# Tile loads ahead of the region fills, two early transposes, an exponential and an addition on other engines, and a new order of the result rows

### What is the reference?

```
x = x + gnn(layernorm(x), adj)      # 8 heads, scores masked by adj, softmax, @ Wo + bo
h = layernorm(x)
logits = h @ gate_w + gate_b                                # 16 experts
top_probs, top_idx = top_k(softmax(logits), 2)              # two of them for each node
top_probs = top_probs / sum(top_probs)
hidden = silu(h @ w1[e]) * (h @ w2[e])                      # 128 -> 256
out = x + sum over the two e of top_probs[e] * (hidden @ w3[e])
```

### What does the change do?

The sync engine issues 64 loads ahead of the fills. The transposes of the first two tiles, their rounding and their split move from tile steps of their own to the last attention step. The exponential of the last four graphs' gates, on ScalarE before, is taken on GpSimd as a power of e, ahead of the first tile's scatter. The addition of epsilon to the variance goes from GpSimd to VectorE, at the end of a step. And the four graphs of a chunk have their pairs of result rows side by side in `expert_rows`, 4 KB for each partition where four pieces of 1 KB lay apart.

```diff
+    LOADED_FIRST = 4 * RING
...
-            for t in range(2 * RING):
+            for t in range(LOADED_FIRST):
                 load_tile(t, t % RING, t < RING)
...
-            with sp.Fori(2 * RING, NT - RING + 1, RING) as t:
+            with sp.Fori(LOADED_FIRST, NT - RING + 1, RING) as t:
...
-            ys_v = ys[0:TOPK * TOKENS, :].rearrange("(c g p k) d -> c p g (k d)", g=CHUNK, p=P, k=TOPK)
+            ys_v = ys[0:TOPK * TOKENS, :].rearrange("(c p g k) d -> c p g (k d)", g=CHUNK, p=P, k=TOPK)
...
-            g_.iota(dest[:, :, :], [[TOPK * P, QUAD], [1, TOPK]], base=0, channel_multiplier=TOPK,
+            g_.iota(dest[:, :, :], [[TOPK, QUAD], [1, TOPK]], base=0, channel_multiplier=TOPK * QUAD,
...
-                    if live(t + APPLY):
-                        wait_apart(pool, s["mv1_done"], t + APPLY + 1)
-                    if live(t - 3):
-                        wait_apart(pool, s["mv2_done"], t - 2)
-                    g_.tensor_scalar(var_eps[:, b, :], mean_var[:, b, :, 1], EPS, None, ALU.add
-                                     ).then_inc(s["eps_done"], 1)
...
+            def last_gap_exps():
+                wait_apart(pool, s["gap_done"], G // QUAD)
+                wait_apart(pool, s["gap_den_done"], G // QUAD - 1)
+                wait_apart(pool, s["gates_done"], G // QUAD - 1)
+                g_.tensor_tensor(gap_exp[:, :], euler[:, :], gap[:, :], ALU.pow).then_inc(s["gap_exp_done"], 1)
...
             scatter_late(G - 6)
+            last_gap_exps()
             scatter_tile(0, 0)
...
+                if live(t + STATS) or live(t - 2):
+
+                    b = (k + 1) % 2
+                    if live(t + STATS):
+                        wait_apart(dve, s["mv1_done"], t + STATS + 1)
+                    if live(t - 2):
+                        wait_apart(dve, s["mv2_done"], t - 1)
+                    wait(dve, s["rstd_done"], t + STATS - 1)
+                    v.tensor_scalar(var_eps[:, b, :], mean_var[:, b, :, 1], EPS, None, ALU.add
+                                    ).then_inc(s["eps_done"], 1)
                 if static(t) and t == G:
+                    split_tile(0, 0)
+                    split_tile(1, 1)
                     scale_heads(t - 1)
...
                 if static(t) and t == G:
+                    round_tile(0, 0)
+                    round_tile(1, 1)
                     recip_out(t - 1)
...
-                if t == ROUTE_A:
-                    gap_exps(G // QUAD)
...
+                if static(t) and t == G:
+
+                    pe.wait_ge(s["table_done"], 2)
+                    load_columns(LAG)
+                    transpose_tile(0, 0, 0)
+                    transpose_tile(1, 1, 1)
```

More of the change, by code:

```diff
@@ L11 @@
+import math
 from contextlib import ExitStack
@@ L89, in graph_attention_moe @@
     ONE_BANK = 12
-    assert NT1 > 2 * RING and SNAP_STEP >= T_LOOP_END and LIST_COLUMN + 2 * NT1 <= 512 and LIST_D < ONE_BANK < TILE_LOOP
+    LOADED_FIRST = 4 * RING
+    assert NT1 > LOADED_FIRST and SNAP_STEP >= T_LOOP_END and LIST_COLUMN + 2 * NT1 <= 512 and LIST_D < ONE_BANK < TILE_LOOP
     PIECES = 64
@@ L131, in graph_attention_moe @@
         pair_of = sb("pair_of", [P, 4])
-        neg_half = sb("neg_half", [P, 2])
+        neg_half, euler = sb("neg_half", [P, 2]), sb("euler", [P, QUAD])
         expert_iota, region_base = sb("expert_iota", [P, E]), sb("region_base", [P, E])
@@ L247, in run_tiles @@
         def run_tiles(eng, tile_step, behind_tile, list_made):
-            first, last = -2, NT + 3
+            last = NT + 3
             start = TILE_LOOP
             end = start + (NT - 2 - start) // RING * RING
-            for t in range(first, start):
+            for t in range(0, start):
                 tile_step(t, t % RING)
@@ L273, in one_bank, with in_bank @@
             return static(n) and n < ONE_BANK
+        def in_bank(n, b):
+            if static(n) and n < 2:
+                return bank[n]
+            return bank[6 if one_bank(n) else 6 + b]
         def done_of_bank(n):
@@ L372, in _ @@
             g_.memset(neg_half[:, :], -0.5)
+            g_.memset(euler[:, :], math.e)
             g_.memset(one[:, :], 1.0)
@@ L639, in list_done, with split_tile @@
                 v.tensor_scalar(row_at[:, at], row_f[:, at], float(FILL_ROW), None, ALU.min).then_inc(s["table_done"], 1)
+            def split_tile(g, b):
+                dve.wait_ge(s["tile_T_hi_done"], g + 1)
+                wait(dve, s["gemm1_psum"], g - 1)
+                v.tensor_tensor(tile_T_lo[:, b, :], in_bank(g, b)[:, 0:P], tile_T_hi[:, b, :].bitcast(F32), ALU.subtract
+                                ).then_inc(s["tile_T_lo_done"], 1)
             def step(t, k):
@@ L789, in tile_step @@
                 g = t + 1
[L790 to L796, removed]
+                if not static(g) or 2 <= g < NT:
+                    split_tile(g, (k + 1) % 2)
                 if not static(t) or 0 <= t < NT:
@@ L852, in _, with round_tile @@
             a = nc.scalar
+            def round_tile(g, b):
+                act.wait_ge(s["tile_T_psum"], g + 1)
+                wait(act, s["gemm1_psum"], g - 1)
+                a.copy(tile_T_hi[:, b, :], in_bank(g, b)[:, 0:P]).then_inc(s["tile_T_hi_done"], 1)
             def gap_exps(count):
@@ L925, in tile_step @@
                 g = t + 1
[L926 to L930, removed]
+                if not static(g) or 2 <= g < NT:
+                    round_tile(g, (k + 1) % 2)
                 if not static(t) or 0 <= t < NT:
@@ L974, in list_counts, with transpose_tile @@
                 mm(qk_bank[0:E, LIST_COLUMN:LIST_COLUMN + 1], counts[0:1, :], one[0:1, :], start=True, stop=True).then_inc(s["counts_psum"], 1)
+            def transpose_tile(g, b, u):
+                pe.wait_ge(tile_loaded[u], g + (RING - u))
+                if not static(g) or g > 2:
+                    pe.wait_ge(s["tile_T_lo_done"], done_of_bank(g))
+                tr(in_bank(g, b)[:, 0:P], tile_in[:, u, 0:D], ident[:, :]).then_inc(s["tile_T_psum"], 1)
             def list_upto(n):
@@ L995, in list_table, with load_columns @@
                 last.then_inc(s["table_psum"], 1)
-            def step(t, k):
+            column_regs = [pe.alloc_register(f"columns{i}") for i in range(LAG + RING)]
+            def load_columns(t):
+                count = min(LAG + RING, NT - (t - LAG)) if static(t) else LAG + RING
+                at = slice(t - LAG, t - LAG + count) if static(t) else bass.ds(t - LAG, count)
+                pe.load(column_regs[0:count], w_at[0:1, at])
+            def step(t, k):
+                if static(t) and t == G:
[3 more added lines that the diff above has]
+                    transpose_tile(1, 1, 1)
                 def absent_edges(h):
@@ L1123, in _ @@
             run_steps(pe, step)
[L1125 to L1133, removed]
             def columns(i):
@@ L1139, in due @@
                 return not static(g) or 0 <= g < NT
+            pe.wait_ge(s["experts_loaded"], 16 * 4)
             pe.wait_ge(s["w12_lo_done"], SPLIT_STEPS)
@@ L1146, in tile_step @@
                     i = t
-                    if t == 0:
-                        load_columns(LAG)
                 elif i == LAG:
@@ L1156, in tile_step @@
                     wait(pe, s["hidden_done"], t - 1)
+                    if static(t) and t < 2:
+                        pe.wait_ge(s["tile_T_lo_done"], t + 1)
                     mm(bank[b][:, :], tile_T_hi[:, b, :], w12_hi[:, bass.ds(2 * col, UP)],
@@ L1172, in tile_step @@
                     last.then_inc(s["gemm2_psum"], 1)
[L1173 to L1178, removed]
+                if due(t + 2):
+                    transpose_tile(t + 2, k % 2, (k + 2) % RING)
                 g = t - 1
```

### What does the profiler show before the change?

How to read it: one execution, slowest core, us unless ns; L and a number is a source line. 1 busy time by engine, 2 the same in 40 slices (tenths; PEclk the granted TensorE clock), 3 DMA queues, 4 the chain that set the end, 5 groups by cost and what they waited for, 6 DMA issues and landing times.

```text
span 661.0 us, 21098 instructions
## 1 busy us (share of the span) xinstructions
PE 575.7 (87%) x4692; PEld 491.7 (74%) x4693; DVE 489.1 (74%) x1783; ACT 449.7 (68%) x1925; POOL 424.6 (64%) x656
## 2 busy tenths in 40 slices
PE   2999899999999999999999689949999999999300
PEld 2788787887887888878888468838898898898300
DVE  3789989898998989989998566626666666666284
ACT  1799788898988988989998456525565565565200
POOL 5322888887787777877887557746666666557400
PEclk9999999999999999999999799969999999999755
DMA  6994000000000000000002112333332322222299
GB/s 161 291 333 134 27 26 22 31 27 27 25 24 26 25 26 25 25 26 25 25 26 71 45 58 66 107 101 93 96 89 80 88 81 75 78 69 70 75 356 337
DMA packets 61958, 56.00 MB, mean 85 GB/s; under 512 B 8607, under 2 KB 53415, under 8 KB 61888
## 3 DMA queue, kind: packets, MB, share of 16 engines
q1 hardware_dynamic: 53184, 38.34, 20.6%
q0 software_dynamic: 8704, 16.93, 7.7%
HBM read 33.00 MB, written 23.28 MB: 85 GB/s over the span
## 4 chain that ended last, share of the span: by engine, by line
PE 68%; issue 8%; POOL 5%; ACT 5%; DMA 4%; SPq 4%; DVE 4%; POOLq 0%; ACTq 0%; DVEq 0%
PE bank L1009 12%; PE bank L1170 9%; PE bank L1017 6%; PE bank L1157 5%; PE bank L1159 5%; PE bank L1162 5%; PE bank L1185 4%; PE bank L1030 4%; PE bank L1002 3%; POOL slots L425 3%; PE bank L1178 2%; DMA w_sb<-expert_rows 2%; PE bank L1099 2%; ACT probs L867 2%; PE bank L1120 2%
## 5 line engine op out<-in xcount | busy, mean ns | idle before, releaser
L468 POOL DMA_INDIRECT expert_rows<-probs,tile_in x144 | 139.8, 971 | 84.5 <-issue 58.8
L867 ACT ACTIVATE probs<-bank,neg_max 128x128 f32<-128x128 f32 x512 | 182.4, 376 | 16.4 <-DVE neg_max L668 15.1
L425 POOL DMA_INDIRECT slots<-rows,slot x128 | 134.9, 1054 | 38.4 <-issue 38.1
L1009 PE MATMUL bank<-k_parity,q_pairs 128*128 128x256 f32 x512 | 134.0, 384 | 0.0
L801 DVE TENSOR_TENSOR q_pairs<-q_pairs,bank 128x256 f32<-128x256 f32 x144 | 60.7, 421 | 81.8 <-ACT q_pairs L935 81.5
L935 ACT ACTIVATE q_pairs<-bank 128x256 f32<-128x256 f32 x144 | 55.3, 384 | 88.4 <-PE bank L1162 88.3
L867 ACT ACTIVATION_READ_ACCUMULATOR probs<-bank,neg_max 128x1 f32 x512 | 109.0, 213 | 0.0
L1170 PEld LDWEIGHTS bank<-w_sb,probsT 128*128 128x128 f32 x576 | 86.7, 191 | 13.6 <-issue 0.7
L1009 PEld LDWEIGHTS bank<-k_parity,q_pairs 128*128 128x128 f32 x512 | 88.1, 192 | 7.3 <-issue 0.4
L668 DVE TENSOR_REDUCE neg_max<-bank 128x4 f32<-128x512 f32 x128 | 87.5, 684 | 1.1 <-PE bank L1009 1.1
L1170 PE MATMUL bank<-w_sb,probsT 128*128 x576 | 88.0, 276 | 0.1
(11 more groups left out here) (147 smaller groups left out, 1243.9 us busy)
## 6 DMA issues: line engine op xcount, KB each, us to landing
tile_in<-slots SPq DMA_DIRECT2D x144, 65.0 KB
w_sb<-expert_rows SPq DMA_DIRECT2D x16, 512.0 KB, 6.7
w_sb<-in_L_ffn_w SPq DMA_DIRECT2D x2, 2048.0 KB, 19.2
out<-x_all SPq DMA_DIRECT2D x16, 256.0 KB, 5.9
expert_rows<-probs,tile_in POOLq DMA_INDIRECT x144, 2.3
slots<-rows,slot POOLq DMA_INDIRECT x128, 2.4
slots<-fill SPq DMA_DIRECT2D x17, 65.0 KB
adj_all<-in_adj SPq DMA_DIRECT2D x1, 768.0 KB, 8.9
```

The source lines that it names most:

```text
L425: g_.indirect_dma_start(out=xs, out_offset=bass.IndirectOffsetOnAxis(ap=slot[:, at, u, c:c + 1], axis=0), in_=rows[:, ring, c, :], in_offs ...
L468: g_.indirect_dma_start(out=ys, out_offset=bass.IndirectOffsetOnAxis(ap=tile_in[:, u, D + 1:D + 2].bitcast(I32), axis=0), in_=tile_out[:, ...
L867: ex = a.activation(probs[:, k % 2, head, :], score_bank[2 * (k % 2) + h][:, i * P:(i + 1) * P], ACT.Exp, bias=neg_max[:, k % 2, head:head ...
L1009: last = mm(at[:, 2 * j * P:2 * (j + 1) * P], q_pairs[:, k % 2, 2 * h + j, :], k_parity[:, k % 2, :, :].rearrange("p a n -> p (a n)"), sta ...
```

### How fast was the old version?

| | before |
|---|---|
| median of 3 runs (663.53 to 668.36) | 667.4 us |
| profiled execution | 662.77 us, span 661.0 us |
| TensorE, VectorE, ScalarE, GpSimd busy | 87%, 74%, 68%, 64% |
| TensorE busy in 50 to 350 us (attention) | 97 to 99% |
| in 350 to 400 us (the stage border) | 41.08 of 50 us, granted clock 0.93 |
| in 430 to 440 us | 0.82 of 10 us, granted clock 0.63 |
| in 450 to 600 us (tiles) | 9.0 to 10.0 of 10 us |
| in 625 to 645 us (the results) | 0; DMA share 1.10, 357 GB/s |
| DMA queue q1 (sync engine) | 53184 packets, 38.34 MB, 20.6% of 16 engines' span |
| DMA queue q0 (GpSimd) | 8704 packets, 16.93 MB, 7.7% |

### What did the forecast say?

TensorE was taken to bound nearly everything ahead of the last 40 us, the DMA engines the tail. Fills 5.5, transposes 3, exponential 2, less 1, tail 2.5 summed to 12 us, so 655.5 us, range 648 to 663.

### Faster or slower?

The edit saved 2.6% of the run time.

The changed kernel takes 649.25 us (median of 4 runs, 648.24 to 649.96) against 665.74 before (4 runs, 663.53 to 668.36): ratio 0.9742, 95% interval 0.9712 to 0.9773, so 2.3 to 2.9% faster. The profiled execution took 648.24 us, its span 646.5 us, 14.5 us less than the span before.

A forecast was written before the change was run, and what follows sets the result against it.

The forecast's parts named there:

- The term of the fills: TensorE's 9.2 us wait for one tile: a stall of 3 to 4.5 us stays, gain 5 to 6 us.
- the lead of the loads at tile 63: Loads ahead of the fills: about 0.2 us a tile won from nearly nothing at tile 27, so 7 to 8.5 us.
- Stage border: Early transposes save about 3 us, dropping ScalarE's table loads 2 to 2.5, less 1 to 2 that GpSimd may take back.
- taking the exponential off ScalarE: At the stage border: two table loads of 1.27 us go, worth 2 to 2.5 us.
- The first step: At the stage border: early transposes save about 3 us of the 4.6 us wait for tile_T_lo.
- the toll: At the stage border: GpSimd, without a break from 397 to 430 us, may take back 1 to 2 us as waits for tiles.
- The tail: DMA engines full at the end: fewer packets save up to 4 us, of which VectorE lets through about 2.5.
- Epsilon: Moving the addition lightens GpSimd, which TensorE doesn't wait for: worth nothing.
- The rival: Epsilon's waits hold VectorE 0.2 us in 64 attention steps, fills' stall stays: 675 us; slower by over 1% given 0.06.

### Why was the prediction right, and which terms were mis-sized?

The forecast was 655.5 us within 648 to 663; the kernel took 649.25. Direction, range and main mechanism held, and the gain was 16.5 us where 12 were summed. The terms were less good than the total. In the trace of the changed kernel, 14.5 us shorter, the fills gave 9.0 us where 5.5 were forecast, the stage border 2.7 where 4 were, the end of the program 1.4 where 2.5 were, and the attention stage 1.0 where nothing was (0.5 more came between tile 64 and the last tile). The misses partly offset each other, which is luck.

**Main cause: the place of the fills.** Before, the sync engine wrote sixteen fills (tiles of zero rows behind the experts' regions) after the load of tile 31, and TensorE stood 9.2 us for tile 32. With 64 loads ahead of them the fills still hold the loads up for 13.8 us, but TensorE waits only 1.9 us, because loaded tiles are in store. This edit alone took the kernel before from 665.8 to 653.8 us (ratio 0.9826, 0.9779 to 0.9872); taken back out of the whole change it leaves 660.3 us (0.9894), so it is worth 10 to 12 of the 16.5 us (0.9894 less 0.9742, times 666, is 10.1; 665.8 less 653.8 is 12.0). In the traces it is 9.0 to 9.2 us net, by what tile 64 gains over tile 30.

**The term of the fills was too small.** A gain of 5 to 6 us was predicted, with a wait of 3 to 4.5 us left. The step that was mis-sized is the lead of the loads at tile 63 (the time that a loaded tile lies ready before TensorE reads it), put at 7 to 8.5 us: next to nothing at tile 27, growing by 0.2 us a tile, with the last tile's 8.7 us as a guide. The start was right. In the chain of the changed kernel that load lands as TensorE comes to read it:

```profile
415.68 3.17 DMA tile_in<-slots
...
418.90 0.33 PE bank L1008
```

Load 63 was issued at 462.20 and read at 474.41; with 1.85 us of landing, as the next load has it, the lead is 10.4 us. Two things made it larger. From tile 27 to tile 63 TensorE took 1.54 us a tile ((474.41 - 418.90) / 36), not the 1.47 of a step, mostly because it stops about 1 us for the rounded tile at each lap of 16 tiles (8 waits, 7.2 us, from 370 to 610 us); the loads came each 1.29 us ((462.20 - 415.68) / 36). The lead thus grew by 0.25 us a tile, 9 us in all. And the landing shrank from 3.17 to 1.85 us, another 1.3. The wait follows: 13.8 us of delay, less 10.4 of lead and the 1.6 that TensorE still worked after it began to read tile 63, leaves 1.8; 1.9 was measured.

Two more pieces were left out. After the wait before, the granted clock was 0.50 (439 to 442.7 us), TensorE's lower level of 1.2 GHz, and the tiles behind it lost some 1.8 us more (11.0 us lost from tile 30 to 33, 9.2 of them the wait); after the wait of 1.9 us in the changed kernel it stayed at 1.00. And the wait before was not always 9.2 us: with the fills put back into the changed kernel it was 11.1, as the fills took 3.96 us to land instead of 2.22. The profiled execution of before was among the shortest of its runs (662.77 of 662.65 to 669.43), which agrees with larger losses in the others; no trace of those runs shows it.

**Stage border: a gain with another toll.** The forecast was 3 us for transposing the first two tiles early, out of the 4.6 us that TensorE waited for a tile's split into high and low halves (`tile_T_lo`), 2 us for taking the exponential off ScalarE, less 1. The first step failed: tile 1 came earlier, but the waits for the split still add up to 4.6 us in the changed kernel, from 355 to 450 us (total, times, longest):

```profile
PE bank L1008 <- DVE tile_T_lo L656: 3.6, 3, 2.1
...
PE bank L1197 <- DVE tile_T_lo L656: 1.0, 1, 1.0
```

In the changed kernel tile 1 starts 4.93 us earlier, tile 4 only 2.21 and tile 6 3.51, of which about 1 us comes from the attention stage. What takes the lead back shows in the timeline of the changed kernel (start, length, engine, line, operation, and in brackets the idle time before it with what ended it):

```profile
374.13 0.98 POOL L434 DMA_INDIRECT slots<-rows,slot  x1 [1.87 <-issue]
...
375.11 0.76 POOL L444 TENSOR_TENSOR rstd<-var_eps,neg_half 128x2 f32<-128x2 f32 x1
...
375.91 0.41 DVE L760 TENSOR_SCALAR rows<-x_all,mean_var,rstd 128x256 f32<-128x256 f32 x1 [1.81 <-POOL rstd L444]
...
377.06 0.27 DVE L656 TENSOR_TENSOR tile_T_lo<-bank,tile_T_hi 128x128 fp32r<-128x128 f32 x1
...
377.47 0.30 PE L1008 MATMUL bank<-ident,tile_in 128*128 128x128 f32 x1 [2.11 <-DVE tile_T_lo L656]
```

GpSimd reaches the power for the last graph only behind its scatter, VectorE waits 1.81 us for that power with the tile's split behind it, and TensorE waits 2.11 us for the split. The forecast named waits for loaded tiles as the toll; before tile 64 the only such wait was one of 0.13 us, for tile 27, and the toll was this one. With the transposes put back the kernel took 651.34 us, with the exponential put back 650.50; each interval overlaps that of the whole change. The granted clock of the border, 366 to 396 us, differed too: 0.94 in the trace of the changed kernel, 0.72 and 0.89 in these two, and 0.77 in two kernels that kept the whole border and started tile 30 2.2 us later than the changed kernel. So the split of these few microseconds isn't settled. The table loads took 1.28 us each in the kernel that has them again; the Trainium skill, ScalarE: Activation LUTs, section "What ACT_TABLE_LOAD costs", has 1283 ns for the load, which agrees, and 1380 ns of drain with it. The trace shows no drain of its own: the exponential starts 1.29 us after its load does.

**The tail: the size about right, its cause less sure.** 2.5 us were forecast from an estimate of 10 ns of fixed time a packet. From the first load of results to the end, the three kernels traced with 1 KB pieces take 37.8 to 38.0 us, the five with 4 KB pieces 35.4 to 36.6. The rate rose from 354 to 386 GB/s in the first 15 us. The 10 ns were not measured by themselves: the packets of the sync engine's queue took 20.6% of 661.0 us on 16 DMA engines before and 20.8% of 646.5 us after, 1.7 us less on each for 6144 packets fewer, which gives an estimate of some 4 ns a packet. The Trainium skill, DMA: Bandwidth & Descriptors, section "Bandwidth", gives each core about 358 GB/s of HBM when both cores of a domain stream. This kernel runs on one core, and with 4 KB pieces it moved 386 GB/s, above that share.

**Epsilon: put at nothing, and not settled.** It was dismissed because TensorE does not wait for GpSimd. With epsilon put back on GpSimd the kernel took 652.67 us (ratio 0.9784, 0.9756 to 0.9812, against 0.9742, 0.9712 to 0.9773, for the whole change): 2.8 us by the ratios, but the intervals overlap. The attention stage ended some 0.9 us earlier on average in the five traces with epsilon on VectorE than in the three with it on GpSimd, yet those five spread over 1.0 us themselves. So a gain is likely, and neither its size nor its cause is shown.

**The rival fell.** It was said that VectorE's new waits would slow 64 steps by 0.2 us, with the fills' wait kept whole, for 675 us (its terms, 12.8 us more and 6.5 us of other gains on 667.4, come to 673.7). VectorE did get busier (93.62 of 100 us in 250 to 350, 90.45 before), yet TensorE stayed at 99.26 of 100 (99.13) and ended the stage 1.0 us earlier; the wait for the fills fell to 1.9 us.

### What carries over to other kernels?

A detour of the loading queue that can't be shortened costs what it exceeds the lead of the loads by: let it start where the lead has grown, and read that lead in the middle of the stage as issue to use, less that load's own landing (3.17 us for tile 27 here, 1.81 for tile 62). When two engines run at nearly the same pace (1.54 and 1.29 us a tile here), use the mean over many steps with their pauses; the 0.07 us a tile that pauses added here made 2.6 us of lead in 36 tiles. And look at the granted clock of a stretch before a difference of 2 us in it is put down to an edit.

### What did the runs show of the hardware?

Almost equal waits of TensorE ended at different clocks. After 1.87 us for tile 64 the changed kernel went on at a granted clock of 1.00. After 1.77 us in the run with the old result rows it fell. In three other kernels it stayed at 1.00 after 1.47, 1.76 and 1.92 us. Windows around the wait of 1.77 us (busy time of PE, its weight loads, DVE, ACT, POOL; then clock, DMA share, GB/s):

```profile
478.00:482.00 4.00, 2.23 (x13) 1.77 (x13) 1.10 (x4) 1.30 (x4) 1.94 (x2) 0.92 0.34 92
482.00:485.00 3.00, 3.00 (x14) 2.71 (x14) 1.27 (x4) 0.91 (x3) 0.97 (x1) 0.54 0.22 54
```

The clock of 0.54 is close to the lower level (1.2 of 2.4 GHz). From tile 62 to tile 80 that run lost 3.7 us of what it had gained on the kernel before, the changed kernel 2.2. The landing of the same sixteen fills, from the last issue, ranged from 2.22 to 3.96 us in seven traces.
